# Down sums earlier on VectorE, single fp32 tiles between the first products, and four tiles multiplied on a block diagonal

## The edit

It has five parts. The last four tiles of the second group (12 to 15) are multiplied as four matmuls of 128 rows and 128 columns each, on a block diagonal that VectorE clears and ScalarE fills (`pair_up`); these tiles get a PSUM bank each and are copied out one by one (`keep_tile`). Three such tiles instead of two stand between the first products, and one instead of two ahead of them. The "spread" of the first group's maximum moves half a tile ahead, those of the second group ("turn", "spread") move one product back. On VectorE `add_down(0, 5)` moves ahead of the turning and unpacking of pair 1's weights, `add_down(0, 6)` ahead of `difference_of(1, T1)`, and `scale(0, GATE, 1)` behind two reductions. On ScalarE `down_hi(0, 0)` moves ahead of two copies, and the two early `rescale` calls of group 0 move later, the second behind the first two splits of group 1.

```diff
-FIRST_ORDER = ((GATE, C11), "tile 0", (GATE, C21), "tile 1", (UP, C11), "turn", (UP, C21), "spread", (GATE, C12),
-               (GATE, C22), (UP, C12), (UP, C22))
+FIRST_ORDER = ((GATE, C11), "tile 5", (GATE, C21), "tile 6", (UP, C11), "tile 7", (UP, C21), "turn", (GATE, C12),
+               "spread", (GATE, C22), (UP, C12), (UP, C22))
...
+    PAIRED = TT - TILES // 2
...
+        paired = split[:, 1, 1].rearrange("p q t -> p (q t)").bitcast(F32).rearrange("p (t d) -> p t d", d=P)
...
+        def tile_bank(n, i):
+            return bank[:, 2 * n + i, :].rearrange("p (k t) -> p k t", k=KC)
...
+            def pair_up():
+                for t in range(PAIRED, TT):
+                    act.wait_ge(mix_gathered[t], 16)
+                for b in range(2):
+                    side = slice(b * C, (b + 1) * C)
+                    nc.scalar.activation(paired[side, 0:TT - PAIRED, side], mix[side, PAIRED:TT, :], ACT.Copy
+                                         ).then_inc(paired_done, 1)
+
+            def keep_tile(n, i):
+                act.wait_ge(h_ready, TILES + 2 * n + i + 1)
+                t = 2 * n + i
+                nc.scalar.activation(raw[1][:, :, t * P:(t + 1) * P], tile_bank(n, i), ACT.Copy).then_inc(h_full_done, 1)
...
             weights_hi(0, GATE, 2)
+            pair_up()
...
-            keep_half(1, 2, 0)
-            keep_half(1, 2, 1)
+            keep_tile(2, 0)
+            keep_tile(2, 1)
             act.wait_ge(units_ready, 1)
             gelu(0, C11)
-            keep_half(1, 3, 0)
-            keep_half(1, 3, 1)
-            rescale(0, B11)
             down_hi(0, 0)
+            keep_tile(3, 0)
+            keep_tile(3, 1)
             down_hi(0, 1)
             gelu(0, C21)
             inter_hi(0, C11)
-            rescale(0, B21)
+            rescale(0, B11)
             inter_hi(0, C21)
             act.wait_ge(h_factor_done, 2)
             hidden_hi(1, B11)
             hidden_hi(1, B21)
+            rescale(0, B21)
...
             largest_h(0, 2)
-            scale(0, GATE, 1)
             largest_h(0, 3)
             most_h(0)
+            scale(0, GATE, 1)
...
             inter_lo(1, C21)
+            add_down(0, 5)
             turn(1, UP, 1)
             shift(1, DOWN, 0)
             shift(1, DOWN, 1)
             mask(1, DOWN)
             scale_units(1, DOWN)
-            add_down(0, 5)
+            add_down(0, 6)
             difference_of(1, T1)
-            add_down(0, 6)
             inter(1, C12)
...
+                    if j == 1 and n == 1 and i == 0 and kc == 3:
+                        spread(h_largest[:, 0:1], 1, h_largest_done, 1, h_top_done)
...
-                pe.wait_ge(mix_gathered[TILES + 2 * n + i], 16)
-                hidden_tile(1, n, 2 * n, i)
+                t = TILES + 2 * n + i
+                if t < PAIRED:
+                    pe.wait_ge(mix_gathered[t], 16)
+                    hidden_tile(1, n, 2 * n, i)
+                    return
+                pe.wait_ge(paired_cleared, 2)
+                pe.wait_ge(paired_done, 2)
+                for kc in range(KC):
+                    made = nc.tensor.matmul(
+                        tile_bank(n, i)[:, kc], acc[:, t, :].rearrange("p (m k) -> p k m", k=KC)[:, kc],
+                        paired[:, t - PAIRED, :], start=True, stop=True)
+                made.then_inc(h_ready, 1)
...
             second_tile(1, 0)
-            spread(h_largest[:, 0:1], 1, h_largest_done, 1, h_top_done)
             second_tile(1, 1)
             second_tile(2, 0)
-            second_tile(2, 1)
```

More of the change, by code:

```diff
@@ L216, in build @@
         h_lo_done = [sem(f"h_lo_done{j}") for j in range(2)]
+        paired_cleared = sem("paired_cleared")
+        paired_done = sem("paired_done")
         mix_gathered = [sem(f"mix_gathered{k}") for k in range(TT)]
@@ L717, in _ @@
             nc.vector.memset(ones[:, :], 1.0).then_inc(identity_made, 1)
+            for b in range(2):
+                nc.vector.memset(paired[b * C:(b + 1) * C, 0:TT - PAIRED, (1 - b) * C:(2 - b) * C], 0.0
+                                 ).then_inc(paired_cleared, 1)
             dve.wait_ge(behind_made, 1)
@@ L1182, in _ @@
                     pe.wait_ge(h_power_done, 1)
-                    second_tile(3, int(what[-1]))
+                    second_tile(int(what[-1]) // 2, int(what[-1]) % 2)
             for what in SECOND_ORDER:
```

## What the kernel has to compute

```python
w = weights[conditions]                            # 32 samples, each a 64x64 matrix
h = jnp.einsum('bct,bcd->bdt', x, w)               # x: 32 x 64 x 512, fp32
xt = h.reshape(2048, 512)
gate = xt @ Wg.T                                   # Wg, Wu: 4096 x 512, 4-bit codes with a scale per 32
up = xt @ Wu.T
inter = gelu_tanh(gate) * up
out = x + (inter @ Wd.T).reshape(x.shape)          # Wd: 512 x 4096, 4-bit codes as well
```

## Baseline

| what | value |
|---|---|
| median of 3 runs | 970.69 us (969.88 to 970.74) |
| profiled execution, its own time | 969.21 us |
| its span | 967.4 us |
| PE busy | 955.2 us (99% of the span) |
| DVE, POOL, ACT busy | 738.0, 420.3, 379.8 us |
| PE in the chain that ended last | 94% of the span |
| waits of PE: for gathered weights at the start, for `add_down` once | 6.1 us, 2.8 us |

### Its profile

One profiled execution on the slowest core, in us unless ns is written; L12 is line 12 of the kernel. 1 busy time (PEld: TensorE's weight loads), 2 busy tenths in 40 slices (PEclk: granted clock), 3 DMA queues, 4 the chain that ended last, 5 costly groups with the idle time before them and its releaser, 6 DMA issues.

```text
span 967.4 us, 12594 instructions
## 1 busy us (share of the span) xinstructions
PE 955.2 (99%) x4516; PEld 445.6 (46%) x4516; DVE 738.0 (76%) x948; ACT 379.8 (39%) x546; POOL 420.3 (43%) x369
## 2 busy tenths in 40 slices
PE   7998999999999999999999999999999999999998
PEld 7743444444444444444444444444444444444443
DVE  4978787777868778686877768687776868778546
ACT  2583453343434333333443333443333343433321
POOL 5568583442616344261534527144351724536000
PEclk9999999999999999999999999999999999999999
DMA  8401101110100111011011101101110010100013
GB/s 223 77 12 21 15 13 17 19 12 12 24 12 13 13 23 13 12 19 16 13 12 22 15 13 16 21 13 12 18 19 12 13 24 13 12 1 0 1 44 131
DMA packets 143360, 23.92 MB, mean 25 GB/s; under 512 B 138626, under 2 KB 138626, under 8 KB 143298
## 3 DMA queue, kind: packets, MB, share of 16 engines
q1 hardware_dynamic: 142290, 22.60, 13.4%
q0 software_dynamic: 384, 0.39, 0.2%
q10 hardware_dynamic: 624, 0.12, 0.1%
HBM read 18.89 MB, written 4.19 MB: 24 GB/s over the span
## 4 chain that ended last, share of the span: by engine, by line
PE 94%; ACT 2%; DVE 2%; issue 1%; DMA 0%; SPq 0%; DVEq 0%
PE bank L1078 30%; PE bank L1080 30%; PE bank L1079 30%; PE bank L1062 3%; DVE shifted L733 0%; ACT hidden L520 0%; ACT split L584 0%; DVE acc L873 0%; ACT hidden L525 0%; DMA split<-L_cond_weights 0%; ACT hidden L513 0%; DVE h_full L837 0%; DVE h_full L833 0%; ACT w_down L556 0%; DMA who_first<-itok_B 0%
## 5 line engine op out<-in xcount | busy, mean ns | idle before, releaser
L1078 PE MATMUL bank<-hidden,w_hi 128*128 128x512 f16 x888 | 337.6, 380 | 0.0
L1079 PE MATMUL bank<-hidden,w_hi 128*128 128x512 f16 x888 | 337.6, 380 | 0.0
L1080 PE MATMUL bank<-hidden,w_lo 128*128 128x512 f16 x888 | 337.6, 380 | 0.0
L873 DVE SCALAR_TENSOR_TENSOR acc<-bank,down_unit,acc 128x512 f32<-128x512 f32 x256 | 189.6, 741 | 83.7 <-PE bank L1080 82.4
L1078 PE MATMUL bank<-w_down,split 128*128 128x512 f16 x512 | 194.5, 380 | 2.8 <-DVE acc L873 2.8
L1080 PE MATMUL bank<-w_down,split 128*128 128x512 f16 x512 | 194.6, 380 | 0.0
L1079 PE MATMUL bank<-w_down,split 128*128 128x512 f16 x512 | 194.5, 380 | 0.0
L575 ACT ACTIVATE part<-part,gate_unit 128x512 f32<-128x512 f32 x90 | 64.8, 720 | 243.8 <-DVE part L850 243.8
L1078 PEld LDWEIGHTS bank<-hidden,w_hi 128*128 128x128 f16 x888 | 86.9, 98 | 111.1 <-ACT part L563 9.4
L850 DVE TENSOR_TENSOR part<-bank,part 128x1024 f32<-128x1024 f32 x90 | 109.2, 1213 | 34.9 <-PE bank L1080 33.4
L1080 PEld LDWEIGHTS bank<-hidden,w_lo 128*128 128x128 f16 x888 | 87.0, 98 | 105.3 <-issue 0.8
(11 more groups left out here) (95 smaller groups left out, 815.6 us busy)
## 6 DMA issues: line engine op xcount, KB each, us to landing
acc<-x SPq DMA_DIRECT2D x8, 512.0 KB, 5.7
packed<-L_ffn_gate_W_packed SPq DMA_DIRECT2D x64, 64.0 KB
packed<-L_ffn_up_W_packed SPq DMA_DIRECT2D x64, 64.0 KB, 2.0
packed<-L_ffn_down_W_packed SPq DMA_DIRECT2D x64, 64.0 KB, 2.3
out<-acc SPq DMA_DIRECT2D x16, 256.0 KB, 2.0
scales<-L_ffn_gate_scales SPq DMA_DIRECT2D x64, 4.0 KB
scales<-L_ffn_up_scales SPq DMA_DIRECT2D x64, 4.0 KB, 2.0
scales<-L_ffn_down_scales SPq DMA_DIRECT2D x64, 4.0 KB, 2.2
```

The costliest lines, as they stand in the source:

```text
L873: nc.vector.scalar_tensor_tensor(tile, down_bank(k), down_unit[:, u % 2:u % 2 + 1], tile, ALU.mult, ALU.add).then_inc(acc_done, 1)
L1078: nc.tensor.matmul(ps, a_hi, b_hi, start=(opens and n == 0), stop=False, skip_group_check=True)
L1079: nc.tensor.matmul(ps, a_hi, b_lo, start=False, stop=False, skip_group_check=True)
L1080: made = nc.tensor.matmul(ps, a_lo, b_hi_for_lo, start=False, stop=(n == len(terms) - 1), skip_group_check=True)
```

## Expected

TensorE was taken to bound the kernel, racing VectorE, ScalarE and GpSimd where the change acts. A kept 0.7 to 0.8 us against a possible 1.7 us of lower clock was taken as -0.2 us: 970.5 us, range 967.5 to 972.8.

## On the chip

The kernel needs nearly the same time, 0.26% more.

| | before | with the change |
|---|---|---|
| median of 9 runs | 970.00 us (969.1 to 971.1) | 972.55 us (971.98 to 974.11) |
| ratio, 95% interval | | 1.0026 (1.0017 to 1.0036) |
| profiled execution, its span | 967.4 us | 971.7 us |

A forecast was written before the change was run, and what follows sets the result against it.

The forecast's parts named there:

- the wait that takes the place of the removed stall: Ahead of unit 2's second UP product: TensorE would wait there for unit 1's last inter, starting near 103.4 us.
- the chain to it grows by one down sum: The VectorE, ScalarE and GpSimd chain to unit 1's last inter would begin one add_down, 0.74 us, later.
- the VectorE chain "hardly moves": At the third down tile: add_down(0, 0) ends at 70.77 us and its chain stays, so TensorE's 2 us become a wait.
- TensorE gaining 2 us in front of it: By the end of the first products: TensorE about 2 us earlier, from fewer records in the block-diagonal tiles.
- the 1.4 us of slack: Between the end of unit 1's last inter, 102.71 us, and unit 2's second UP product, 104.13 us: only 1.4 us.
- the forecast had it 0.7 us earlier: Unit 2's second UP product would start near 103.4 us instead of 104.13, so 0.7 to 0.8 us are kept.
- a mis-sized term: Second group's last four fp32 tiles: half the records each, an estimated 0.8 us less per tile of 2.08 us.
- The lower clock: Before unit 2's second UP product, 93.37 to 104.13 us: the old stall also cost 1.7 us at a lower clock.
- a middle way between that and none: For the whole kernel: little more than nothing taken, -0.2 us, as the new wait might or might not lower the clock.
- the forecast's own sum: If the new wait ahead of unit 2's second UP product lowers the clock equally, the gain becomes a 0.9 us loss.

## Looking back

### Why the prediction was wrong

The forecast was 970.5 us within 967.5 to 972.8, most likely no change over 0.2%; the kernel took 972.55, 2.5 us or 0.26% more than before (interval 0.17 to 0.36%). The forecast foresaw the wait that takes the place of the removed stall; it did not foresee that all that leads up to this wait would come later.

**The main cause.** The change finishes the second token group's maximum later: the group's last fp32 tile stands behind one more product, and the two small matmuls that turn that maximum into a row and spread it over the partitions ("turn", "spread") stand one product further back. The first VectorE step behind "spread" came 29.9 us after the first group's "turn" instead of 27.2. From there a chain over VectorE, ScalarE and GpSimd leads to unit 1's last `inter` (the product of gate and up that a later matmul reads), for which TensorE waited 3.07 us ahead of unit 2's second UP product. That product started 1.7 us later, counted from the same "turn" (79.38 for 77.66). In the profiled execution a lower clock behind the wait cost 1.4 us more, but the loss does not rest on it: in five of the nine runs the mean granted clock was 1.000, against 0.998 in the profiled one, and these took 972.14 us in the median, still 2.1 more than before. With the last tile, "turn" and "spread" moved forward again, TensorE's work unchanged, the kernel took 971.29 us (ratio 1.0013); with the down sums back in their old places as well 969.96 (1.0002, the kernel before). With only the sums put back it took 971.55 (1.0014). So undoing either takes away about half of the loss, and undoing both all of it; the intervals of the single steps overlap, those of 1.0026 (1.0017 to 1.0036) and 1.0002 (0.9993 to 1.0011) do not.

**What held.** The forecast said that removing the 2.84 us stall ahead of the eighth down tile would only show a later wait, ahead of unit 2's second UP product, and that the chain to it grows by one down sum. So it was: the wait of 3.07 us stands there, and the chain, from the VectorE step behind "spread" to that `inter`, is 0.7 us longer (48.9 us on average in the four kernels with the sums ahead, 48.2 in the four without). Moved alone on the kernel before, the sums took away the stall and brought a wait of 3.06 us there, and the time stayed (ratio 1.0003, interval 0.9994 to 1.0012).

**The step that failed: that the VectorE chain "hardly moves".** It was read as fixed, with TensorE gaining 2 us in front of it. But this chain begins at TensorE, with the second group's last tile and "spread", and both were moved back. Instead of staying, it came 2.7 us later at its head. ScalarE's first split of that group, which before waited for nothing, waited 0.87 us for the spread maximum and came 2.4 us later. With the chain 0.7 us longer from there and the 1.4 us of slack used up, the product came 1.7 us later; the forecast had it 0.7 us earlier. Of the 2.4 us, 1.7 go with the place of the tile, "turn" and "spread" (with these three moved forward alone, the down sums in their old places, the split came 28.5 us behind the first "turn" instead of 30.2). About 0.5 are slower matmuls of the first product in this execution (5.08 us for its twelve, before 4.60); whether the change brought these stays open.

**Behind it, a mis-sized term.** Block-diagonal tiles were put at 0.8 us less each, by half the records. One takes 1.76 us at the higher clock (40.94 to 42.70), where the old form took 2.02 (39.96 to 41.98): 0.26 less. Three of these between the first products cost 5.3 us where two old ones cost 4.0, so the third was not nearly paid for. Nor did one tile fewer ahead of them help much: the first product then waited 0.87 us for its operands. By the first down tile TensorE had not gained 2 us but lost 0.9, counted from "turn" (37.56 for 36.68).

**The lower clock.** The forecast counted 1.7 us for it if the new wait brought it too, and took a middle way between that and none. That step held. In the profiled execution it came: behind the wait, the rest of the kernel took 864.7 us for 863.3. In five of the nine runs the mean granted clock of 1.000 leaves no room for it, and between those and the three at 0.998 (972.95 us in the median) lie 0.8 us. Before, it cost about 1.4 us of the way to the second UP product: without it that product could have started at 102.7, when `inter` ended, instead of 104.1; in 51 of the 54 runs of the kernel before that were taken beside the experiments, the mean clock was 0.998. With the sums moved alone it was 0.998 in ten of eleven. Even counted in full, the forecast's own sum was only 0.9 us slower; what is left is the later head of the chain.

**Not the cause.** With only the block diagonal, ScalarE's new order, the moved scaling and the earlier first "spread", the kernel took 969.28 us (ratio 0.9997, interval 0.9988 to 1.0006). With only the order of the first products put back it took 971.24 us in runs that spread from 968.93 to 973.82; in its profile VectorE reached the maximum late and TensorE waited 2.72 us in another place, so that kernel says little.

### What to carry to other kernels

When a matmul is moved in the list of the engine that bounds a kernel, follow what waits for its result before counting what it saves: a chain over the slower engines that starts there moves with it. A removed stall is worth the slack to the next wait, here 1.4 us of 2.84, less what the reordering adds to the chain that ends there. And a stall that only moves may take its lower clock along, here in ten of eleven runs with the sums moved alone and in four of nine with the whole change, so that is not counted as won either.

### What the runs showed of the hardware

- An fp32 tile as eight matmuls of 64 rows and 64 columns takes 2.0 us (16 records, 0.13 us each). As four of 128 by 128 it takes 1.76 us where the fp16 matmuls behind it start 0.22 us apart, and 2.02 us where they start 0.43 apart (two tiles from 31.84 to 35.88 in the kernel with the old order of the first products): half the records, at most 13% less time.
- Waits of the same length did and did not lower the clock. After 2.44 us (the kernel with the block diagonal but the old order and sums) and 2.84 us (before) the granted clock was 0.59 over the next 4.2 us. After 2.83 us, with the down sums alone put back, it stayed at 1.00, and in five of the nine runs of the change the mean clock of 1.000 leaves no room for such a stretch anywhere:

```profile
95.80:100.00 4.20, 4.10 (x19) 1.88 (x20) 2.54 (x4) 2.26 (x3) 4.20 (x3) 1.00 0.55 58
```

- Of the first product's twelve matmuls about 12, 12, 12 and 7 started 0.43 us apart in the four kernels in which TensorE had waited 0.87 us ahead of them, 9, 9, 5 and 3 in the four in which it had not. The granted clock reads 1.00 there all the same (with the change 1.00 over 35.9 to 40.8 us), so at the start of a trace the spacing of the matmuls has to be read. The Trainium skill (TensorE: Matmul & The Clock Gate, Part 1) says that the number of matmuls at the lower clock differs from run to run. The traces agree: the first four kernels have the same list up to there and show 12 and 7. A difference of one profile by up to 2 us can come from this alone (9 matmuls by 0.21 us).
